# A two-layer gated cross-attention block on one core: the opening rearranged over all engines, later one-hots made inside the tiles, new orders between the layers

### What is the reference?

```
x = x + tanh(g_xattn[0]) * L0_xattn(layernorm(x), ctx, indices)    # 64 picked keys of 256 per query, 16 heads of 8
x = x + tanh(g_ffn[0])   * L0_ffn(layernorm(x))                    # 128 -> 512 -> 128, sine transform, relu
x = x + tanh(g_xattn[1]) * L1_xattn(layernorm(x), ctx, ctx)        # all 1601 keys, 16 heads of 64
x = x + tanh(g_ffn[1])   * L1_ffn(layernorm(x))                    # 128 -> 384 -> 128, silu(gate) * up

# L0_xattn
c_kv = x_kv @ W_kv_down.T
c_sel = c_kv[arange(b)[:, None, None], indices]          # picks may repeat
kv = (c_sel @ W_kv_up.T).reshape(b, nq, K, 2, H, HD)
attn = softmax(q . k * SCALE) over the 64 picks
out = attn . v @ W_out.T
# L0_ffn
hidden = x @ W1 + b1
q = hidden + (cos(theta) * w_real + sin(theta) * w_imag) * w_imag * sin(theta + hidden * 0.1) * 0.1
out = relu(q) @ W2 + b2
```

### What does the change do?

- Loads: the gates come first. The key and query weights of layer 0 come as they are (128 x 128) and not repeated four times in memory; GpSimd repeats them. Jobs wait for their own weights alone.
- GpSimd counts out a ramp for the one-hots; clearing V0 moves to VectorE. GpSimd makes no one-hots any more.
- ScalarE takes the square root of the first normalisation after one stored job, and not after three, and packs half of the first tile's counts.
- One-hots: a quarter (two tiles) in eight operations over a broadcast ramp, in the opening for tiles 0 and 1, and inside tiles 0, 2 and 4 for those after.
- Between the layers: both halves are normalised ahead of the trigonometric factors; ScalarE makes the high parts of the key weights and of the context; first keys, relus, second products, the residual update of the second half and its statistics stand in another order; two extra matmuls stand before the first transposes.

```diff
+            sp.dma_start(graw[:, :], gates.partition_broadcast(P)).then_inc(s_gate, 16)
             load_keys(0)
             sp.dma_start(w0[:, 0, :], wdT).then_inc(s_c0, 16)
+            sp.dma_start(wkr[:, :], wk4).then_inc(s_wkr, 16)
             sp.dma_start(X[:, :, :], x.rearrange("(t p) d -> p t d", p=P)).then_inc(s_x, 16)
             sp.dma_start(picks_i[:, :], idxT).then_inc(s_pk, 16)
-            sp.dma_start(wk[:, :, :], wk4).then_inc(s_w0, 16)
+            sp.dma_start(wqr[:, :], wq4).then_inc(s_wqr, 16)
...
-            pool.wait_ge(s_hl, 1)
-            for a in range(HIGHS // 2):
-                later_highs(a)
-            pool.wait_ge(s_w0, 16 * 5)
+            pool.iota(ramp_i, pattern=[[1, HIGHS], [0, HIGHS]], base=0, channel_multiplier=0)\
+                .then_inc(s_ri, 1)
+            pool.wait_ge(s_ri, 1)
+            pool.tensor_copy(ramp[:, :, :], ramp_i).then_inc(s_rm, 1)
+
+            def spread_weights(dst, raw):
+
+                return pool.tensor_copy(
+                    dst[:, :, :].rearrange("p g (r w) -> p g r w", w=GW),
+                    raw[:, :].rearrange("p (g o w) -> p g o w", g=GROUPS, o=1)
+                    .to_broadcast([P, GROUPS, P // GW, GW]))
+
+            pool.wait_ge(s_wkr, 16)
+            spread_weights(wk, wkr).then_inc(s_wsp, 1)
+            pool.wait_ge(s_wqr, 16)
+            spread_weights(wq, wqr).then_inc(s_wsp, 1)
             mask_queries(0)
             mask_queries(1)
-            for a in range(HIGHS // 2, HIGHS):
-                last = later_highs(a)
-            last.then_inc(s_oh2, 1)
...
             for n in range(FIRST):
-                if n == 3:
+                if n == 1:
                     ln_scalar(a, 0)
-                if n == FIRST - GROUPS:
+                    a.preload_act_table_set("natural_log_exp_and_others")
+                if n == 4:
                     transpose_scalar(a, 0, 0, 6)
                 store_job(n)
+            a.wait_ge(s_cnt, 1)
+            for q in range(QUADS):
+                rows = slice(HIGHS * q, HIGHS * (q + 1))
+                last = a.activation(packed[rows, :, 0:GF],
+                                    PS[rows, 7, :].rearrange("p (g s b) -> p b g s", s=QUADS, b=LOWS)
+                                    [:, :, :, q], ACT.Copy)
+            last.then_inc(s_ext0, 1)
...
+            def one_hots(tp, s):
+
+                n = QUADS * tp + s
+                cols = slice(HIGHS * n, HIGHS * (n + 1))
+                spread = lambda row, m: row[:, cols].rearrange("p (o g) -> p o g", o=1)\
+                    .to_broadcast([P, m, HIGHS])
+                v.tensor_tensor(A[:, n, :, :], spread(high, HIGHS), ramp[:, :, :], ALU.is_equal)
+                v.tensor_tensor(Bm[:, :, cols], spread(low, LOWS), ramp[:, 0:LOWS, :], ALU.is_equal)\
+                    .then_inc(s_oh, 1)
+
+            v.wait_ge(s_w0, 16 * 3)
+            for n in range(1, 4):
                 split_job(n)
-            for b in range(LOWS):
-                last = v.tensor_scalar(Bm[:, b, :], low[:, :], float(b), None, ALU.is_equal)
-            last.then_inc(s_oh, 1)
-            for n in range(FIRST - GROUPS, FIRST):
-                split_job(n)
+            for s in range(QUADS):
+                one_hots(0, s)
...
                     later_split(t, hp)
+                    if t % 2 == 0 and t + 2 < NT and hp in (2, 4, 6, 7):
+                        one_hots(t // 2 + 1, (2, 4, 6, 7).index(hp))
...
             ln_moments(v, 1, X)
+            ln_apply(v, 1, X, XN)
             ln_moments(v, 2, X)
-            ln_apply(v, 1, X, XN)
+            ln_apply(v, 2, X, XN)
             v.wait_ge(s_ths, 1)
...
+            ln_scalar(a, 1)
+            a.wait_ge(s_wkl, 16)
+            a.activation(WKH[:, :], wkraw[:, :], ACT.Copy).then_inc(s_wk, 1)
             transpose_scalar(a, 1, 0, 6)
+            ln_scalar(a, 2)
             a.wait_ge(s_th, 4)
+            a.activation(trig[:, 4:6, :], trig[:, 2:4, :], ACT.Sin).then_inc(s_ths, 1)
             store_turns(0)
+            high_turned(0)
             store_turns(1)
+            sines(0)
+            high_turned(1)
             transpose_scalar(a, 1, 1, 7)
-            sines(0)
...
+            for _ in range(2):
+                pe.matmul(PS[:, 0, :], ident[:, :], W1[:, :], start=True, stop=True)
             transpose_tensor(pe, 0, 1, 6)
...
-            for n in range(FC0, 2 * FC0):
-                second(n)
+            second(FC0)
+            second(FC0 + 1)
...
+                        if i == -2 and name == "s0":
+                            second(FC0 + 2)
+                            second(FC0 + 3)
...
+                        if i == -2 and name == "m0":
+                            add_first(1)
+                            ln_moments(v, 4, X)
```

More of the change, by code:

```diff
@@ L138, in program @@
         picks_i = eb("picks_i", [P, NT * P // 2], I32)
+        ramp = eb("ramp", [P, HIGHS, HIGHS], BF16)
         high = eb("high", [P, NT * P // 2], BF16)
@@ L147, in program @@
         P0 = eb("P0", [P, 2, 2, KEYS0])
+        ramp_i = P0[:, :, :, :].rearrange("p a b k -> p (a b k)").bitcast(I32)\
+            .rearrange("p (a g) -> p a g", a=HIGHS)
         mx0 = eb("mx0", [P, H0])
@@ L158, in program @@
         away = eb("away", [P, NT, PICK])
+        wkr, wqr = (away[:, 2 * n:2 * n + 2, :].rearrange("p a k -> p (a k)") for n in range(2))
         GC = eb("GC", [P, KEYS0])
@@ L242, in program @@
         s_idxf = sem("idx_float")
-        s_pk, s_pf, s_hl, s_oh, s_oh2 = (sem(n) for n in (
-            "picks_loaded", "picks_split", "high_low_ready", "first_onehots_ready", "later_onehots_ready"))
+        s_wkr, s_wqr, s_wsp = (sem(n) for n in ("wk_loaded", "wq_loaded", "weights_spread"))
+        s_pk, s_pf, s_hl, s_oh, s_ri, s_rm = (sem(n) for n in (
+            "picks_loaded", "picks_split", "high_low_ready", "onehots_ready", "ramp_counted", "ramp_ready"))
+        s_ext0 = sem("first_counts_packed")
         s_cnt, s_ext, s_ct, s_c1, s_log, s_nv, s_mask = (sem(n) for n in (
@@ L417, in load_keys @@
                     .then_inc(s_c0 if half == 0 else s_c0b, 16)
+            sp.dma_start(graw[:, :], gates.partition_broadcast(P)).then_inc(s_gate, 16)
             load_keys(0)
             sp.dma_start(w0[:, 0, :], wdT).then_inc(s_c0, 16)
+            sp.dma_start(wkr[:, :], wk4).then_inc(s_wkr, 16)
             sp.dma_start(X[:, :, :], x.rearrange("(t p) d -> p t d", p=P)).then_inc(s_x, 16)
             sp.dma_start(picks_i[:, :], idxT).then_inc(s_pk, 16)
-            sp.dma_start(wk[:, :, :], wk4).then_inc(s_w0, 16)
+            sp.dma_start(wqr[:, :], wq4).then_inc(s_wqr, 16)
             sp.dma_start(w0[:, 1, :], wvT).then_inc(s_w0, 16)
-            sp.dma_start(wq[:, :, :], wq4).then_inc(s_w0, 16)
+            sp.dma_start(sel[:, :], select).then_inc(s_w0, 16)
             sp.dma_start(w0[:, 2, :], woT).then_inc(s_w0, 16)
-            sp.dma_start(sel[:, :], select).then_inc(s_w0, 16)
             load_keys(1)
             sp.dma_start(idxi[:, :, :], idx.rearrange("(t p) k -> p t k", p=P)).then_inc(s_idx, 16)
-            sp.dma_start(graw[:, :], gates.partition_broadcast(P)).then_inc(s_gate, 16)
             sp.dma_start(W1[:, :], w1).then_inc(s_ff, 16)
@@ L508, in _ @@
             pool.memset(identb[:, :], 0.0).then_inc(s_const0, 1)
-            pool.memset(V0[:, :, :, :], 0.0).then_inc(s_vz, 1)
             pool.iota(iota_i[:, :], pattern=[[1, KEYS0]], base=0, channel_multiplier=0)\
@@ L517, in _ @@
             pool.wait_ge(s_const, 2)
[L519 to L523, removed]
             def mask_queries(t):
@@ L534, in mask_queries, with low_weights, low_turned @@
                     masked_group(pool, t, t % 2, g).then_inc(s_qm, 1)
-            pool.wait_ge(s_hl, 1)
-            for a in range(HIGHS // 2):
-                later_highs(a)
-            pool.wait_ge(s_w0, 16 * 5)
+            pool.iota(ramp_i, pattern=[[1, HIGHS], [0, HIGHS]], base=0, channel_multiplier=0)\
[11 more added lines that the diff above has]
+            spread_weights(wq, wqr).then_inc(s_wsp, 1)
             mask_queries(0)
             mask_queries(1)
-            for a in range(HIGHS // 2, HIGHS):
-                last = later_highs(a)
-            last.then_inc(s_oh2, 1)
             for t in range(2, NT):
                 mask_queries(t)
[L547 to L551, removed]
+            def low_weights(part):
+                cols = slice(PAIRS * P // 2 * part, PAIRS * P // 2 * (part + 1))
+                pool.wait_ge(s_wk, 1)
+                pool.tensor_tensor(WKL[:, cols], wkraw[:, cols], WKH[:, cols].bitcast(F32), ALU.subtract)\
+                    .then_inc(s_wk, 1)
+            def low_turned(c):
+                cols = slice(CH * c, CH * (c + 1))
+                pool.wait_ge(s_cth, c + 1)
+                pool.tensor_tensor(CTL[:, cols], RAW[:, cols], CTH[:, cols].bitcast(F32),
+                                   ALU.subtract).then_inc(s_ctl, 1)
             def split_queries(j):
```

(100 more changed lines are left out.)

### What did one profiled run look like?

How to read it: one execution, slowest core, us unless ns; L and a number is a source line. 1 busy time by engine, 2 the same in 40 slices (tenths; PEclk the granted TensorE clock), 3 DMA queues, 4 the chain that set the end, 5 groups by cost and what they waited for, 6 DMA issues and landing times.

```text
span 1039.0 us, 19116 instructions
## 1 busy us (share of the span) xinstructions
PE 961.8 (93%) x6613; PEld 777.7 (75%) x6613; DVE 747.5 (72%) x1651; ACT 712.2 (69%) x1546; POOL 375.8 (36%) x509
## 2 busy tenths in 40 slices
PE   4698884589999999999999999999999999999977
PEld 2566662367888888888888888888888888888754
DVE  4867777846777777777777777777777777677774
ACT  3488795656767777777776777777767777777642
POOL 7952113252332252633324353322253633333000
PEclk9699998789999999999999999999999999999998
DMA  5000003221121112112221122121112111211000
GB/s 142 1 2 2 2 2 116 63 49 49 43 74 49 48 43 76 43 43 74 49 53 43 45 79 53 43 80 48 43 44 75 43 43 45 57 43 43 17 1 21
DMA packets 32899, 49.02 MB, mean 47 GB/s; under 512 B 5920, under 2 KB 26656, under 8 KB 32800
## 3 DMA queue, kind: packets, MB, share of 16 engines
q1 hardware_dynamic: 32800, 47.77, 17.4%
HBM read 12.49 MB, written 0.52 MB: 13 GB/s over the span
## 4 chain that ended last, share of the span: by engine, by line
PE 74%; DVE 4%; issue 1%; ACT 1%; DVEq 0%; ACTq 0%
PE PS L978 19%; PE PS L961 11%; PE PS L990 10%; PE PS L998 9%; PE PS L991 9%; PE PS L963 4%; PE PS L1007 3%; PE PS L903 2%; PE PS L905 2%; PE PS L904 2%; PE PS L940 1%; DVE negpart L1759 1%; DVE PL L1771 1%; ACT PU L1291 1%; PE PS L1063 1%
## 5 line engine op out<-in xcount | busy, mean ns | idle before, releaser
L1771 DVE TENSOR_TENSOR PL<-PS,PH 123x512 fp32r<-123x512 f32 (+1 forms) x416 | 283.9, 690 | 187.9 <-ACT PH L1301 184.7
L1301 ACT ACTIVATE PH<-PS 123x512 fp32r<-123x512 f32 (+1 forms) x416 | 246.2, 601 | 212.4 <-PE PS L978 212.4
L978 PEld LDWEIGHTS PS<-ident,PU 128*123 128x123 f32 (+1 forms) x1664 | 236.3, 185 | 53.8 <-issue 23.7
L978 PE MATMUL PS<-ident,PU 128*123 128x128 f32 (+1 forms) x1664 | 260.5, 278 | 2.4 <-ACT PU L1291 1.1
L1759 DVE TENSOR_REDUCE negpart<-PS 128x1 f32<-128x804 f32 x256 | 242.0, 987 | 6.7 <-PE PS L963 5.2
L1291 ACT ACTIVATE PU<-PS,negmax 128x804 f32<-128x804 f32 (+1 forms) x256 | 235.1, 928 | 10.6 <-DVE negmax L1762 10.6
L998 PE MATMUL PS<-PL,CNH 123*128 123x512 f32 (+1 forms) x416 | 192.2, 462 | 0.0
L568 POOL CAST KN<-K 128x402 fp32r<-128x402 f32 x128 | 67.2, 525 | 305.8 <-ACT K L1234 305.6
L961 PE MATMUL PS<-KN,QN 64*128 64x402 f32 x768 | 175.8, 361 | 1.4 <-ACT PU L1291 0.8
L963 PE MATMUL PS<-KX,QX 64*128 64x402 f32 x768 | 175.1, 360 | 0.0
L990 PE MATMUL PS<-PH,CNH 123*128 123x512 f32 (+1 forms) x416 | 169.7, 408 | 0.3 <-ACT OS L1307 0.3
(11 more groups left out here) (173 smaller groups left out, 1227.3 us busy)
## 6 DMA issues: line engine op xcount, KB each, us to landing
KX<-KN SPq DMA_DIRECT2D x128, 201.0 KB, 3.1
QX<-QN SPq DMA_DIRECT2D x64, 128.0 KB, 2.3
RAW<-in_ctxN SPq DMA_DIRECT2D x4, 832.0 KB, 4.6
RAW<-in_ctxT SPq DMA_DIRECT2D x4, 804.0 KB, 4.6
AT<-in_keys SPq DMA_DIRECT2D x2, 256.0 KB, 3.7
X<-in_x SPq DMA_DIRECT2D x1, 512.0 KB, 5.0
W<-in_w SPq DMA_DIRECT2D x2, 256.0 KB, 4.1
wkraw<-in_wk SPq DMA_DIRECT2D x1, 512.0 KB, 4.2
```

Of the source, the lines that this page charges most:

```text
L978: last = pe.transpose(PS[0:m, 4 + n % 2, u * P:(u + 1) * P], PU[:, i % 2, u, kt * TK:kt * TK + m], ident[:, :])
L1301: a.activation(PH[0:m, n % 2, :], PS[0:m, 4 + n % 2, :], ACT.Copy).then_inc(s_ph, 1)
L1771: v.tensor_tensor(PL[0:m, n % 2, :], PS[0:m, 4 + n % 2, :], PH[0:m, n % 2, :].bitcast(F32), ALU.subtract).then_inc(s_pl, 1)
```

### How fast was the old version?

| | before |
|---|---|
| time, median of 3 | 1044.71 us |
| time of the profiled execution | 1040.8 us |
| its span | 1039.0 us |
| PE busy | 961.8 us (93%) |
| DVE busy | 747.5 us (72%) |
| ACT busy | 712.2 us (69%) |
| POOL busy | 375.8 us (36%) |
| mean granted TensorE clock | 0.969 |
| PE busy and clock, 30 to 40 us | 4.59 us, 0.50 |
| PE busy and clock, 40 to 50 us | 10.00 us, 0.52 |
| PE busy and clock, 160 to 180 us | 9.25 us of 20; 0.96, then 0.53 |
| PE busy and clock, 200 to 220 us | 11.90 us of 20, 0.66 |
| PE busy and clock, from 220 us | 801.17 us of 819, 0.99 |

### What did the forecast say?

Tile 0 was taken to wait for the first mask and masked queries, with layer 1's loops untouched. Opening, tiles and between the layers summed as 1044.7 - 8 + 4 - 8 = about 1033 us, range 1024 to 1042 us.

### Did it help?

The kernel now needs 1.0% less time.

The kernel after took 1031.45 us, the median of 5 runs (1030.66 to 1036.72), beside 1044.31 us before (5 runs, 1041.41 to 1045.97): ratio 0.9896, with a 95% interval of 0.9877 to 0.9916, or 12.9 us less. The profiled execution of after is the slowest of its five (1036.72 us, span 1034.9 us, clock 0.963), and that of before the fastest of its own (1040.8 us, span 1039.0 us, clock 0.969), so the spans of the two traces differ by only 4.1 us, where the medians differ by 12.9 us.

A forecast was written before the change was run, and what follows sets the result against it.

The forecast's parts named there:

- The opening: Before tile 0: with gates first and one small key-weight load, the first mask should come about 8 us sooner.
- The one-hots: In the opening on VectorE: a quarter of the columns in wide operations takes about 6 us, instead of 8.3 us.
- The tiles: Layer 0, tiles 0, 2 and 4: 6 us of one-hots added against some 4 us free, about 4 us lost over three.
- Between the layers: Feed-forward: normalising first and ScalarE making high parts saves about 5 us, scores and maxima ahead of an update about 3.
- a danger: Between the layers: extra ScalarE work eats the gain; part of the case ending near 1050 us.
- The strongest way to the other side: Slow wide one-hots compete with GpSimd's query masks, three tiles grow 7 us each; near 1050 us; slower by over 0.5%: 0.07.

### Why was the prediction right, and where its terms were not?

The forecast was 1033 us, 1024 to 1042; measured were 1031.45 us. The sum was 8 us won in the opening, 4 us lost in the tiles, 8 us won between the layers. Measured were 11.5 us, some 3 to 4 us, and 4.7 us. The way and the main causes are shown, but two terms missed by over 3 us in opposite ways, and the third came out right although its own working gives 6 us; that the sum came out within 2 us is in part luck.

**The main cause is the opening.** With the opening's part of the change alone the kernel took 1035.86 us beside 1043.74 us, 7.9 us less, and with the part between the layers alone 1039.07 us, 4.7 us less; together 12.6 us, beside 12.9 us for the whole. In the traces the first mask began at 25.98 us and not at 37.51 us.

- The opening: the mask "should come about 8 us sooner". It came 11.5 us sooner: the term was too small. I had put the earlier start down to the loads alone, the gates first and a smaller key weight. With the gates loaded late again the first store came at 12.11 us (6.72) but the mask only 2.6 us later; with ScalarE's square root also put back behind three stored jobs the mask came 7.0 us later, and the kernel took 1036.69 us beside 1043.1 us. So 7.0 of the 11.5 us at the mask, and 3.8 us of the kernel's time, are these two orders, and the larger part is the square root, which my sum did not have. VectorE had waited for it in the kernel before, before it could touch the keys:

```profile
18.05 0.20 DVE L1374 RECIPROCAL rstd<-std 128x8 f32<-128x8 f32 x1 [6.77 <-ACT std L397]
...
20.82 0.73 DVE L1386 SCALAR_TENSOR_TENSOR K<-K,sel,PS 128x512 fp32r<-128x512 f32 x1
...
32.62 2.40 DVE L1412 COPY packed<-PS 32x128 f32<-32x128 f32 x8
```

  The other 4.5 us lie between VectorE's first split of the keys and the mask: 16.7 us before (20.82 to 37.51), 12.05 us after (13.93 to 25.98), and 12.0 us still with both orders put back. In that stretch VectorE's one-hots fell from 6.9 us to 3.9 us and its packing of the counts, of which ScalarE took half, from 2.40 us to 1.18 us.
- The one-hots: a quarter of the columns in wide operations "is about 6 us by my estimate", instead of 8.3 us. They now take 3.9 us (four times 0.69 + 0.29), and I gave the credit to the wrong thing. In a kernel that is the changed one but for narrow one-hots in the opening, with GpSimd idle beside them, they took 3.34 + 0.89 = 4.2 us, and the mask came only 0.6 us later. What shortened them, as far as these traces show, is that GpSimd no longer makes one-hots at the same time (5.4 us for the same 32 instructions then, 3.34 us now) and that only a quarter of the low ones is made.
- The tiles: "about 4 us lost over the three tiles". My own numbers, 6 us added to a tile that has 4 us free, give 2 us for each of three tiles, so 6 us and not 4. What was lost, net, is 3.8 us with the opening's part alone (11.7 us won at the first exponential of layer 0, 7.9 us at the end) and 3.3 us in the whole (11.5 + 4.7 - 12.9), each with one term from a trace and the rest from medians. With the tiles' one-hots left out altogether the kernel took 1027.32 us, 4.1 us less than after by the medians and 5.2 us by the ratios to before; the intervals are some 2 to 3 us wide on each side. The reason was right, a tile that has some VectorE time free, but less than was added: ScalarE's exponentials waited 23.5 us for VectorE, and 15.0 us without the one-hots.
- One trace against the others: the trace of after shows more for the tiles, 9.1 us (136.3 us for the tiles against 127.2). The same tile code took 131.1 to 133.5 us in the traces of four other kernels, so 3 to 5 us of the 9.1 belong to that one execution, which is also 5.3 us over its kernel's median. What stays the same is where the one-hots cost: tile 2 took 19.4 to 19.6 us in all five traces with one-hots in it and 15.5 us in the three without, tile 4 20.1 to 21.0 us against 16.7 to 17.1 us. What varies are tiles 0, 1 and 3. The clock from 60 to 122 us was 0.86 to 0.95 in those five traces and 0.96 to 0.97 in the three without, so the one-hots on VectorE go with a lower clock of TensorE; why is not shown.
- Between the layers: 5 us from normalising first and letting ScalarE make the high parts, and 3 us from maxima that go ahead of an update. The term was too large: 4.7 us in the runs of that part alone, 3.0 us in the trace of after (52.3 to 49.4 us). The first step did happen: the first sine began 18.1 us after the end of the attention before (184.76 less 166.70) and 13.7 us after it now (178.00 less 164.29). But the first feed-forward update, 30.5 us after the same point before (197.15 less 166.70), still came 29.8 us after it (194.06 less 164.29), and 27.8 us with this part of the change alone. The first 4 us were still there when TensorE began the second products, 21.1 us after the end of the attention before and 17.0 us now; from there to the update it took 9.3 us before and 12.8 us now:

```profile
187.84 1.16 PE L867 MATMUL PS<-W,PU 128*128 128x128 f32 x8 [0.84 <-ACT PU L1219]
188.84 1.02 PE L859 MATMUL PS<-XNT,W 128*128 128x512 f32 x2
```
```profile
181.30 2.08 PE L883 MATMUL PS<-W,PU 128*128 128x128 f32 x8 [3.66 <-ACT PU L1258]
183.17 1.91 PE L875 MATMUL PS<-XNT,W 128*128 128x512 f32 x2
...
185.12 0.69 ACT L1245 ACTIVATE PU<-PS,trig 128x512 f32<-128x512 f32 x1 [1.31 <-PE PS L875]
```

  The clock was 1.00 over that stretch before (187.8 to 197.2 us) and 0.56 over its first half now (181.3 to 187.7 us), and up to the update ScalarE waited 4.5 us for TensorE (2.3 us before). In the kernel without the tiles' one-hots, whose code between the layers is the same, the clock was 1.00 there and the stretch took 10.1 us. So 2.7 of the 3.5 us that came back go with TensorE at half clock, of which the sum had nothing. ScalarE also got one copy of 1.06 us and four of 0.53 us more, 3.2 us in all, which I had named only as a danger; no run shows what they cost. At the other end, the maxima now begin 0.9 us after the first scores' start (211.52 less 210.59) and no longer 1.9 us (216.91 less 214.98): 1 us, not 3. The rest of that end's gain, 2.3 us from the first update to the first exponential in all, is scores that start sooner. The deferred update then stands in front of the next maxima, and 1.1 us came back by the third exponential (8.1 us from the first to the third, 9.2 us after).

The strongest way to the other side in the prediction, tiles that grow by 7 us each because wide one-hots compete with GpSimd's query masks, was real in kind: some of them took 1.12 us in place of 0.28 us. It struck only some pairs: in the trace of after, tiles 0, 2 and 4 grew by 2.2, 4.1 and 3.0 us from mask to mask, and not by 7 us.

### What carries over to other kernels?

Before pricing a reordered opening, write down for each in-order engine what it waits for first: here a load of a few bytes that ScalarE awaited and one square root listed behind three stores held back VectorE's chain to the first mask, and putting back just these two cost 7.0 of the 11.5 us won there. Take the price of a VectorE instruction from rows where GpSimd is idle, if the change makes it idle; and work moved off the opening into a steady stage costs what exceeds that stage's free time, here some 4 to 5 us for the 17 us of one-hots in the trace. A single trace can hide or double such a term: compare the same stretch in the traces of kernels that share its code, and the medians, before believing it.

### What did the runs show of the hardware?

- VectorE beside GpSimd. The same narrow comparison, 128x128 bf16, took 0.17 us in the kernel before, with GpSimd busy, and 0.10 us with GpSimd idle in the changed kernel with narrow one-hots. In the tiles a wide low one-hot took 0.28 us alone and 1.12 us beside GpSimd's query masks. Timelines of VectorE and of GpSimd in tile 2 of the kernel after:

```profile
76.98 0.29 DVE L1446 TENSOR_TENSOR Bm<-low,ramp 128x256 bf16<-128x256 bf16 x1
...
80.26 1.14 DVE L1445 TENSOR_TENSOR onehot<-high,ramp 128x1024 bf16<-128x1024 bf16 x1
81.32 1.12 DVE L1446 TENSOR_TENSOR Bm<-low,ramp 128x256 bf16<-128x256 bf16 x1
```
```profile
79.81 2.48 POOL L369 TENSOR_TENSOR QM<-ff,sel 128x512 fp32r<-128x512 f32 x2 [0.65 <-PE PS L717]
```

  The two slow ones start in GpSimd's stretch from 79.81 to 82.29 us, and GpSimd's two instructions are longer there as well (2.48 us, where the two from 77.10 us took 2.06 us). The Trainium skill, page "SBUF — State Buffer", section "Who interferes with whom", says that VectorE and GpSimd share one pair of ports as an exclusive lock, taken by VectorE for two-port modes or two SBUF inputs, and that the second to issue waits. These rows agree in kind: both engines' instructions are longer where they overlap.

- Loading ScalarE's activation table cost 1.28 us and no more. Timeline of the kernel after:

```profile
10.24 0.21 ACT L403 ACTIVATE std<-std 128x8 f32<-128x8 f32 x1 [2.92 <-DVE std L385]
...
10.46 1.28 ACT L1144 ACT_TABLE_LOAD   x1
...
11.76 1.79 ACT L1139 ACTIVATE K<-PS 128x512 fp32r<-128x512 f32 x3
```

  The next instruction starts 1.30 us after the load began. The Trainium skill, page "ScalarE: Activation LUTs", section "What ACT_TABLE_LOAD costs", gives about 2.66 us with a drain; the measurement decides.

- Executions of one kernel differ by up to 6 us (1030.66 to 1036.72 us for after), and the clock in the tiles can fall to half (1.2 GHz) at different places in code that is the same: 0.84 and 0.87 from 60 to 122 us in one trace, 1.00 and 0.84 in another. With half clock, eight second products of the feed-forward and two first ones took 2.08 and 1.91 us, where they took 1.16 and 1.02 us at 1.00.
